# Splitting the table load of a fused attention and 4-bit FFN block in two, and turning one table earlier

### What is the reference?

```python
def _dequant(qweight, scales, qzeros, g_idx):       # w[k,n] = s[g_idx[k],n] * (w4[k,n] - (z4[g_idx[k],n] + 1))
    ...
def xattn(key, value, query):
    sim = einsum('ncs,nds->ncd', key, query) * key.shape[1] ** (-0.5)
    return einsum('ncd,nds->ncs', softmax(sim, axis=1), value)
def ffn(x):
    return (silu(x @ Wg) * (x @ Wu)) @ Wd           # Wg, Wu: 512 x 1376, Wd: 1376 x 512, dequantised
x = x + tanh(g_xattn[0]) * xattn(ctx, ctx, layernorm(x))
x = x + tanh(g_ffn[0])   * ffn(layernorm(x))
```

### Which lines change?

The array of tables is cut in two. The columns that the first chunk needs (24 scale columns of the short chunk, the row numbers of the gate and up one-hots, the gates, two unpacking constants, the 8 gate and up indices: 68 columns) become `first_in`, loaded by ScalarE's queue ahead of all of ScalarE's work. The other 153 columns stay `tables_in`, which SyncE's queue now issues behind the two loads of the first chunk's words, where before it stood ahead of them. The two tables of group counts (40 columns) go away; the index steps use constants instead, and are done for gate and up at the start and for down ahead of its own one-hots.

VectorE does the short chunk's scale remainder, the index steps and the third part of the layout ahead of the statistics of `x`; the remainder of the other columns comes behind weight tile 0, as an instruction of its own. GpSimd lays the short chunk's scales out ahead of three clears, and the long chunk's once the probabilities are made. TensorE turns table 0 ahead of the scores, into bank 6 of PSUM in place of bank 4.

```diff
+N_GU_IDX = 2 * KT
+DOWN_SCALES = BLOCKS * GD
+C_ROW_D = 0
+C_LEFT_GU = C_ROW_D + ROWS
+C_SHIFT_FOUR, C_SHIFT_ALL, C_NIBBLE = range(C_LEFT_GU + 2, C_LEFT_GU + 5)
+C_DOWN_IDX = C_NIBBLE + 1
+C_SCALES = C_DOWN_IDX + PICKS
+C_FIRST = C_SCALES + DOWN_SCALES + LONG_COLS
+C_ROW_GU = C_FIRST + GU_COLS - LONG_COLS
+C_GATES = C_ROW_GU + ROWS
+C_SHIFT, C_NIBBLES = C_GATES + 2, C_GATES + 3
+C_GU_IDX = C_NIBBLES + 1
+T_COLS = C_GU_IDX + N_GU_IDX
...
-        table_ps = [halves[4][:, 0], halves[3][:, 0], halves[1][:, 0], halves[1][:, 1], halves[3][:, 0], halves[3][:, 1], halves[1][:, 1]]
+        table_ps = [halves[6][:, 0], halves[3][:, 0], halves[1][:, 0], halves[1][:, 1], halves[3][:, 0], halves[3][:, 1], halves[1][:, 1]]
...
             sp.dma_start(x[:, :], x_in).then_inc(x_loaded, 16)
-            sp.dma_start(table_words[:, :], tables_in).then_inc(tables_loaded, 16)
             sp.wait_ge(x_loaded, 16)
             for gu in range(2):
                 sp.dma_start(words[0][:, gu, :], words_in[0][:, gu, :]).then_inc(first_words_loaded[gu], 16)
+            sp.dma_start(table_words[:, 0:C_FIRST], tables_in).then_inc(tables_loaded, 16)
             sp.dma_start(zq[:, :, :], zeros_in).then_inc(zeros_loaded, 16)
...
             pool.memset(to_turn[:, :, :, :].rearrange("p u j r -> p (u j r)").bitcast(I32), 0).then_inc(turn_cleared, 1)
+            pool.wait_ge(first_loaded, 16)
+            pool.wait_ge(turn_cleared, 1)
+            pool.tensor_copy(gu_rows(0, short_units), four_times(high_half(scales[:, short_cols]), GI)).then_inc(short_placed, 1)
+            pool.wait_ge(scale_step, 1)
+            pool.tensor_copy(gu_rows(1, short_units), four_times(high_half(scale_left[:, short_cols]), GI)).then_inc(short_placed, 1)
             pool.memset(zeros_to_turn[:, :, :, :].rearrange("p s b r -> p (s b r)").bitcast(I32), 0).then_inc(turn_cleared, 1)
...
-            pool.wait_ge(tables_loaded, 16)
-            pool.wait_ge(turn_cleared, 1)
-            pool.tensor_copy(gu_rows(0, short_units), four_times(high_half(scales[:, short_cols]), GI)).then_inc(short_placed, 1)
-            pool.wait_ge(scale_step, 1)
-            pool.tensor_copy(gu_rows(1, short_units), four_times(high_half(scale_left[:, short_cols]), GI)).then_inc(short_placed, 1)
             pool.wait_ge(ctx_mean_made, 1)
             pool.tensor_scalar(ctx_neg[:, :], ctx[:, :], -1.0, ctx_mean, ALU.mult, ALU.add).then_inc(ctx_centred, 1)
-            for n, source in enumerate((scales, scale_left)):
-                pool.tensor_copy(gu_rows(n, long_units), four_times(high_half(source[:, long_cols]), GI)).then_inc(scales_placed, 1)
             pool.wait_ge(hot_made, 1)
...
+            pool.wait_ge(probs_made, 1)
+            pool.wait_ge(tables_loaded, 16)
+            pool.tensor_copy(gu_rows(0, long_units), four_times(high_half(scales[:, long_cols]), GI)).then_inc(scales_placed, 1)
+            pool.wait_ge(rest_step, 1)
+            pool.tensor_copy(gu_rows(1, long_units), four_times(high_half(scale_left[:, long_cols]), GI)).then_inc(scales_placed, 1)
...
-            def group_step(n):
+            def group_step(n, at, cols, groups, step):
+
+                source = table_words[:, at:at + cols.stop - cols.start]
                 if n == 0:
-                    dve.scalar_tensor_tensor(out=index[:, 0, :], in0=idx, scalar=0.0, in1=tables[:, C_GROUPS:C_GROUPS + N_IDX],
-                                             op0=ALU.is_lt, op1=ALU.mult).then_inc(index_step, 1)
+                    dve.tensor_scalar(index[:, 0, cols], source, 0.0, float(groups), ALU.is_lt, ALU.mult).then_inc(step, 1)
...
+            dve.wait_ge(first_loaded, 16)
+            dve.tensor_tensor(scale_left[:, short_cols], scales[:, short_cols], high_half(scales[:, short_cols]), ALU.subtract).then_inc(scale_step, 1)
+            group_step(0, C_GU_IDX, gu_picks, GI, index_step)
+            group_step(1, C_GU_IDX, gu_picks, GI, index_step)
+            dve.wait_ge(scale_step, 1)
+            dve.wait_ge(turn_cleared, 1)
+            last_parts(short_units, short_cols, short_placed)
+            group_step(2, C_GU_IDX, gu_picks, GI, index_step)
             dve.wait_ge(x_loaded, 16)
             bn_stats(0, x[:, :])
             bn_aggr(0)
             dve.wait_ge(moments_made, 1)
             dve.wait_ge(ident_d_made, 1)
             dve.tensor_scalar(mean_diag[:, :], ident_d[:, :], moments[:, 0, 0:1], None, ALU.mult).then_inc(mean_diag_made, 1)
-            dve.wait_ge(tables_loaded, 16)
-            dve.tensor_tensor(scale_left[:, :], scales, high_half(scales), ALU.subtract).then_inc(scale_step, 1)
-            group_step(0)
-            group_step(1)
-            dve.wait_ge(scale_step, 1)
-            dve.wait_ge(turn_cleared, 1)
-            last_parts(short_units, short_cols, short_placed)
-            group_step(2)
             one_hots()
...
             unpack(words[0][:, 0, :], first_words_loaded[0])
-            for n in (0, 1, 2, 3):
+            weight(0)
+            dve.wait_ge(tables_loaded, 16)
+            dve.tensor_tensor(scale_left[:, 0:short_cols.start], scales[:, 0:short_cols.start], high_half(scales[:, 0:short_cols.start]),
+                              ALU.subtract).then_inc(rest_step, 1)
+            for n in (1, 2, 3):
                 weight(n)
+            dve.wait_ge(rest_step, 1)
             last_parts(long_units, long_cols, scales_placed)
...
             for n in (16, 17, 18):
                 weight(n)
+            for n in range(3):
+                group_step(n, C_DOWN_IDX, down_picks, GD, down_index_step)
             down_one_hots()
...
         def _(act):
+            act.dma_start(table_words[:, C_FIRST:T_COLS], first_in).then_inc(first_loaded, 16)
             act.wait_ge(half_pow_made, 1)
...
-            act.wait_ge(tables_loaded, 16)
+            act.wait_ge(first_loaded, 16)
             act.activation(tanhs[:, :], tables[:, C_GATES:C_GATES + 2], ACT.Tanh).then_inc(tanhs_made, 1)
...
             pe.matmul(spread_ps, ctx_mean.broadcast_to([P, P]), ident[:, :], start=True, stop=True).then_inc(spread, 1)
 
+            pe.wait_ge(ident_b_made, 1)
+            pe.wait_ge(short_placed, 3)
+            turn_tables((0,))
             for t in range(KT):
...
             pe.matmul(score_ps, mean_diag[:, :], ctx_means[:, :], start=False, stop=True).then_inc(scored, 1)
 
-            pe.wait_ge(ident_b_made, 1)
-            pe.wait_ge(short_placed, 3)
-            turn_tables((0,))
             turn_tables((1,))
```

More of the change, by code:

```diff
@@ L107, in build_program @@
     ctx_in = dram("ctx_in", [P, D], F32)
-    tables_in = dram("tables_in", [P, T_COLS], I32)
+    first_in = dram("first_in", [P, T_COLS - C_FIRST], I32)
+    tables_in = dram("tables_in", [P, C_FIRST], I32)
     zeros_in = dram("zeros_in", [P, 2, GU_COLS], I32)
@@ L127, in build_program @@
         scales = tables[:, C_SCALES:C_SCALES + COLS]
-        idx = table_words[:, C_IDX:C_IDX + N_IDX]
         scale_left = sb("scale_left", [P, COLS], F32)
@@ L181, in build_program @@
         x2T_ps = [x2T_bank[0], x2T_bank[1], x2T_bank[2][:, 0:P], x2T_bank[2][:, P:2 * P]]
-        halves = [psum[:, bank].bitcast(BF16).rearrange("p (s n) -> p s n", s=2) for bank in range(6)]
-        table_ps = [halves[4][:, 0], halves[3][:, 0], halves[1][:, 0], halves[1][:, 1], halves[3][:, 0], halves[3][:, 1], halves[1][:, 1]]
+        halves = [psum[:, bank].bitcast(BF16).rearrange("p (s n) -> p s n", s=2) for bank in range(7)]
+        table_ps = [halves[6][:, 0], halves[3][:, 0], halves[1][:, 0], halves[1][:, 1], halves[3][:, 0], halves[3][:, 1], halves[1][:, 1]]
         pick_gu_ps = halves[5][:, 0, 0:2 * P]
@@ L217, in build_program @@
         short_units, long_units = slice(LONG_UNITS, GU_UNITS), slice(0, LONG_UNITS)
-        short_cols, long_cols = slice(LONG_COLS, GU_COLS), slice(0, LONG_COLS)
-        (first_table, x_loaded, ctx_loaded, tables_loaded, zeros_loaded, down_loaded, stored) = (sem(n) for n in (
-            "first_table", "x_loaded", "ctx_loaded", "tables_loaded", "zeros_loaded", "down_loaded", "stored"))
+        down_cols, long_cols, short_cols = slice(0, DOWN_SCALES), slice(DOWN_SCALES, DOWN_SCALES + LONG_COLS), slice(DOWN_SCALES + LONG_COLS, COLS)
@@ L222, in build_program @@
+        (first_table, x_loaded, ctx_loaded, first_loaded, tables_loaded, zeros_loaded, down_loaded, stored) = (sem(n) for n in (
+            "first_table", "x_loaded", "ctx_loaded", "first_loaded", "tables_loaded", "zeros_loaded", "down_loaded", "stored"))
         first_words_loaded = [sem("gate_words_loaded"), sem("up_words_loaded")]
         words_loaded = [None] + [sem(f"words{c}_loaded") for c in range(1, 3)]
-        (ident_made, mean_diag_made, ident_d_made, ident_b_made, index_step, hot_made, hot_down_made, sum_hot_made, down_hot_made, half_pow_made) = (sem(n) for n in (
-            "ident_made", "mean_diag_made", "ident_d_made", "ident_b_made", "index_step", "hot_made", "hot_down_made", "sum_hot_made", "down_hot_made", "half_pow_made"))
```

(52 more changed lines are left out.)

### Where does the old version spend its time?

How to read it: one execution, slowest core, us unless ns; L and a number is a source line. 1 busy time by engine, 2 the same in 40 slices (tenths; PEclk the granted TensorE clock), 3 DMA queues, 4 the chain that set the end, 5 groups by cost and what they waited for, 6 DMA issues and landing times.

```text
span 51.5 us, 1004 instructions; the slowest of 8 cores (51.0 to 51.5 us)
## 1 busy us (share of the span) xinstructions
PE 46.6 (90%) x242; PEld 28.6 (55%) x242; DVE 35.1 (68%) x76; ACT 22.4 (44%) x46; POOL 20.3 (39%) x50
## 2 busy tenths in 40 slices
PE   1999896999999999999999999999999999999800
PEld 1767685694584655142452453352477888888400
DVE  0003688899993899598899999994598997310420
ACT  0917956434629399273491627097440004002000
POOL 3798399900278915867001972008080000000000
PEclk9999999999999999999999999999999999999999
DMA  0095499899983000000000000000000000000032
GB/s 0 2 352 154 71 247 157 248 302 293 315 269 131 24 0 0 0 6 0 0 0 0 0 0 0 0 0 0 13 0 0 0 0 0 0 0 0 0 118 86
DMA packets 1753, 3.59 MB, mean 70 GB/s; under 512 B 202, under 2 KB 1098, under 8 KB 1620
## 3 DMA queue, kind: packets, MB, share of 16 engines
q1 hardware_dynamic: 1604, 3.46, 23.8%
q10 hardware_dynamic: 144, 0.07, 0.5%
HBM read 3.27 MB, written 0.26 MB: 69 GB/s over the span
## 4 chain that ended last, share of the span: by engine, by line
PE 77%; DMA 8%; DVE 4%; issue 2%; SPq 2%; DVEq 1%
PE psum L724 39%; PE psum L745 18%; DMA table_words<-tables_in 8%; PE psum L694 4%; PE psum L683 2%; PE psum L739 2%; PE psum L710 2%; PE psum L790 2%; PE psum L690 2%; DVE hot_gu L385 2%; PE psum L732 1%; PE psum L810 1%; SPq L250 1%; PE psum L826 1%; DVE y L557 1%
## 5 line engine op out<-in xcount | busy, mean ns | idle before, releaser
L724 PE MATMUL psum<-w,x2T 128*128 128x512 f32 (+2 forms) x48 | 21.5, 568 | 0.0
L724 PEld LDWEIGHTS psum<-w,x2T 128*128 128x128 f32 x48 | 8.0, 189 | 6.4 <-issue 5.7
L419 DVE SCALAR_TENSOR_TENSOR w<-words,psum 128x512 f32<-128x512 uint8 (+1 forms) x19 | 11.0, 621 | 0.8 <-PE psum L694 0.6
L745 PE MATMUL psum<-w_down,hiddenT 128*128 128x266 f32 (+1 forms) x40 | 9.5, 386 | 0.0
L745 PEld LDWEIGHTS psum<-w_down,hiddenT 128*128 128x128 f32 x40 | 7.3, 190 | 1.8 <-issue 0.7
L427 DVE SCALAR_TENSOR_TENSOR w_down<-down_words,psum 128x512 f32<-128x512 uint8 (+1 forms) x9 | 5.6, 683 | 1.4 <-PE psum L690 1.3
L276 POOL TENSOR_TENSOR w<-pool_words,pool_scales 128x512 f32<-128x512 bf16 (+1 forms) x5 | 5.5, 1104 | 2.0 <-ACT pool_scales L580 1.6
L580 ACT ACTIVATE pool_scales<-psum 128x512 f32<-128x512 f32 (+1 forms) x7 | 4.0, 573 | 5.2 <-PE psum L694 4.2
L363 DVE BATCH_NORM_STATS2 stats<-x 128x6 f32<-128x512 f32 x2 | 1.4, 694 | 5.8 <-DMA x<-x_in 4.8
L279 POOL TENSOR_TENSOR w_down<-pool_words,pool_scales 128x512 f32<-128x512 bf16 x2 | 2.3, 1165 | 5.2 <-ACT pool_scales L580 5.2
L675 PE MATMUL psum<-const-bfloat16-1.0 128*128 128x256 bf16 x14 | 3.1, 418 | 1.1 <-PEq L101 1.1
(11 more groups left out here) (120 smaller groups left out, 63.8 us busy)
## 6 DMA issues: line engine op xcount, KB each, us to landing
words<-words_in SPq DMA_DIRECT2D x2, 512.0 KB, 7.0
down_words<-down_in SPq DMA_DIRECT2D x1, 1024.0 KB, 10.3
words<-words_in SPq DMA_DIRECT2D x2, 176.0 KB, 2.9
ctx<-ctx_in SPq DMA_DIRECT2D x1, 256.0 KB, 3.0
x<-x_in SPq DMA_DIRECT2D x1, 256.0 KB, 3.2
table_words<-tables_in SPq DMA_DIRECT2D x1, 130.5 KB, 4.3
out<-y SPq DMA_DIRECT2D x1, 128.0 KB, 1.9
zq<-zeros_in SPq DMA_DIRECT2D x1, 88.0 KB, 4.2
```

The lines of the kernel that those rows point to most:

```text
L419: dve.scalar_tensor_tensor(out=w_gu[c][gu][:, t, 0:WIDTH[c]], in0=byte(words[c][:, gu, :], t), scalar=-CENTRE, in1=gather_bank(n)[:, 0:WID ...
L724: mm = pe.matmul(psum[:, acc_bank[c][gu], 0:width], x2T[:, t, :], w_gu[c][gu][:, t, 0:width], start=(t == 0), stop=(t == KT - 1), skip_gro ...
L745: return pe.matmul(down_ps[half][:, 0:width], hiddenT[:, i, :] if stationary is None else stationary, w_down[:, i, at:at + width], start=( ...
```

### How long did it take before?

| | |
|---|---|
| measured, median of 2 | 53.12 us (53.09 to 53.15) |
| profiled execution, its own time | 53.02 us |
| span of the profiled core | 51.5 us (cores 51.0 to 51.5) |
| TensorE matmul busy | 46.6 us, 90% of the span |
| VectorE busy | 35.1 us, 68% |
| ScalarE busy | 22.4 us, 44% |
| GpSimd busy | 20.3 us, 39% |
| share of the chain: TensorE | 77% |
| share of the chain: the load of the tables | 8% |

### What was predicted before the run?

The prediction took TensorE's almost gapless stream from the attention product on as the bound, so its start counts. Its terms, 53.12 - 0.75 + 0.1, were given as 52.45 us, expected between 52.0 and 53.0.

### Faster or slower?

Slower: a run takes 1.7% more time than it did.

The changed kernel is slower: 54.14 us against 53.23 us, a ratio of 1.0168 (95% interval 1.0143 to 1.0194).

What follows compares the result with a forecast made beforehand.

Steps and rivals of the forecast that it cites:

- what was taken off for the new work: VectorE's extra instruction behind weight tile 0, about 0.3 us, and three later index steps: 0.1 us taken off the gain.
- the gain at the start: Scaling of the scores can start at about 7.5 in place of 8.29 us, product near 9.55: 0.75 us gained.
- What bounds the kernel: From the attention product at 10.29 us to the end, TensorE runs almost without a gap; its earlier start counts.
- The way to a slower kernel: Tables' rest lands at 12.5 us, VectorE stalls before tiles 1 to 3, gathers begin at 14.3, not 12.80: 54.6 us.

### Why was the prediction wrong?

The forecast was 52.45 us (its own terms, 53.12 - 0.75 + 0.1, add up to 52.47); the kernel took 54.14, against 53.23 before. The main cause of the measured slowdown: work that the split of the tables left behind the softmax now stands in VectorE's way, and from the start of the attention product to the start of the last four matmuls of the output, the stretch, core 0 needs 38.13 us in place of 37.36. With two of these pieces of work moved to where VectorE is idle, the stretch took 37.52 us and the ratio to the kernel before fell from 1.0168 to 1.0033. Two terms of the forecast missed by about as much: what was taken off for the new work, and the gain at the start.

**What bounds the kernel: right.** From the attention product on TensorE is almost without a gap, so a later start or a new gap goes straight into the time. The gaps that came did so, 0.18, 0.30 and 0.29 us in a row.

**The gain at the start, forecast 0.75 us: the mechanism was right, the size was not.** The forecast said that the scaling of the scores, which stood behind the one-hots on VectorE at 8.29 us, could start when the scores are there, and that the scores would end where they did. On the core that it was read from, core 0, the product started at 9.56 in place of 10.29 us, 0.73 sooner. That this is so near 0.75 is partly luck: the scaling came 0.54 us sooner, at 7.75, and the rest is the softmax behind it, where VectorE's last step took 0.35 us in place of 0.55, which the forecast did not have. And only that core had so much to gain. The one-hots before, on core 0 and then on core 1, with GpSimd's instruction beside them:

```profile
7.40 0.69 POOL L310 TENSOR_SCALAR ctx_neg<-ctx,small 128x512 f32<-128x512 f32 x1
...
7.59 0.78 DVE L385 TENSOR_TENSOR hot_gu<-index,table_words 128x256 bf16<-128x256 f32 x1
```

```profile
7.40 0.43 DVE L385 TENSOR_TENSOR hot_gu<-index,table_words 128x256 bf16<-128x256 f32 x1
...
7.58 0.81 POOL L310 TENSOR_SCALAR ctx_neg<-ctx,small 128x512 f32<-128x512 f32 x1
```

On core 0 GpSimd began first and the one-hots took 0.78 us; on the other seven cores they began first and took 0.42 or 0.43. So the scaling started at 7.62 to 8.14 us there, 0.15 to 0.67 sooner than on core 0. On five of them this was 0.20 to 0.23 us behind the end of the scores, about as on every core after the change (0.19 to 0.24), so earlier one-hots could gain nothing there. Nor did the scores stay: in the two profiled executions they ended at 7.63 us in the mean of the cores before and at 7.86 after, and on the slowest core at 8.54 in place of 7.48. The product started at 9.94 us in the mean before and at 9.88 after, on the latest core at 10.29 and at 10.55.

Over the executions the gain can be had as a remainder. In the mean of the cores, the span less the stretch is 51.33 - 37.36 = 13.97 us before and 51.87 - 38.13 = 13.74 after, 0.23 us less. On the slowest core, which sets the time, it is 0.09 us less (51.70 - 37.36 = 14.34, 52.38 - 38.13 = 14.25).

**What was taken off for new work, forecast 0.1 us: the step that failed.** It measured 0.77 us. The forecast named VectorE's new instruction behind weight tile 0, the scale remainder of the other columns, and took it to be nearly hidden, since tile 3 was ready ahead of the second group of gathers before. It was ready 0.37 us ahead (the four tiles end at 10.62 + 1.81 = 12.43, the gathers begin at 12.80), and a new instruction of 0.26 us with its waits made these gathers 0.18 us late behind the product; weight tile 7, which GpSimd makes behind the unpacking of the zeros that VectorE now does later, cost 0.30 us more. With the rest of the tables loaded early and the remainder done while VectorE waits for the exponentials, the 0.18 us and 0.12 of the 0.30 were gone; the other 0.17 or so stay with a copy on GpSimd that takes 0.59 us in place of 0.34. By the rows VectorE's next unpacking now starts 0.14 us ahead of that copy, where it had been 0.52 us ahead, since VectorE idles for 0.33 us ahead of weight tiles 4 to 6; no run tried this. The three index steps for down were mentioned and given no price of their own. VectorE on core 0 after the change:

```profile
27.13 0.17 DVE L379 TENSOR_SCALAR index<-table_words 128x12 f32<-128x12 int32 x1
27.40 0.17 DVE L382 TENSOR_TENSOR index<-index,table_words 128x12 f32<-128x12 f32 x1
27.67 0.17 DVE L385 TENSOR_SCALAR index<-index 128x12 f32<-128x12 f32 x1
27.95 0.56 DVE L398 TENSOR_TENSOR hot_down<-index,table_words 128x384 bf16<-128x384 f32 x1
```

They hold 27.95 - 27.13 = 0.82 us of VectorE for 0.51 us of busy time, because each waits for the one before. The one-hots for down that read them were in time: TensorE took them up at 30.09 us. The bill came 8 us later: the gathers for tiles 28 to 31 waited for VectorE's tiles, 0.29 us. With these steps alone moved, that wait went and the stretch took 37.84 us.

**The way to a slower kernel that the forecast named: not the cause, though the wait exists.** It let the rest of the tables land at 12.5 us and the second gathers begin 1.5 us late. GpSimd, which waits for these tables, starts on them at 9.61 us on core 0 and at 11.21 at the latest, on core 4, and the second gathers began 2.68 to 2.81 us behind the product on all cores, in place of 2.50 to 2.67. With the three index steps alone moved, one core did wait for them, and its second gathers came 3.08 us behind the product:

```profile
11.41 0.27 DVE L508 TENSOR_TENSOR scale_left<-table_words 128x104 f32<-128x104 f32 x1 [0.30 <-DMA table_words<-tables_in]
```

**The early load as such is not the main cause.** With a load of this size alone added to the kernel before, the stretch stayed at 37.37 us and the ratio was 1.0008 (0.9957 to 1.0058). It may still delay the start: the last packet of `x` ended at 4.40 us in the mean of the cores before, at 4.80 with the load alone and at 4.59 in the changed kernel, in one profiled execution of each.

**Nor is it the early turn of table 0.** With it put back behind the scores, on top of the two repairs, the cores' mean span stayed 51.19 us. It can cost some 0.3 us on a core whose transposes of `x` are slow: on the slowest core of the changed kernel, where they took 1.06 us, the scores began 1.54 us behind the start of these transposes, and at most 1.31 us behind it on such cores where table 0 comes behind.

**A part outside the span, which the forecast didn't have.** The measured time is longer than the slowest core's span by 1.51 to 1.58 us before and by 1.64 to 1.83 after (means 1.55 and 1.76), 0.21 us more. It is there in all kernels made from the changed one (1.60 to 1.88) and not in the kernel before with the load alone (1.49 to 1.57). Merging two of the new semaphores into others left it at 1.71 to 1.78. One difference goes with it: behind the end of the span, by 1.7 to 2.0 us, a load of 8 KB of instructions shows in the DMA records of every core of these kernels, and of no core of the kernel before or of the one with the load alone. What makes the part longer stays open. The sum is then 0.77 - 0.09 + 0.21 = 0.89 of the 0.91 us measured; since the 0.09 is a remainder, the sum only says that nothing is left out.

### What carries over to other kernels?

A small instruction moved or added on an engine that looks idle in places costs time wherever a later product of that engine has less slack than the instruction takes with its waits, so follow the engine's order to the next point where the busy engine reads from it, also 8 us on. Put the remains of a split load where the engine is seen to wait for something else (here 0.49 us for the exponentials and 0.89 us for a group of gathers); here that brought the ratio from 1.0168 to 1.0033, which is no gain yet. A gain read from one core's row should be held against the same row on the others: a row of 0.78 us was 0.42 or 0.43 on seven of eight cores, and the time goes by the slowest core.

### What did the runs show of the hardware?

VectorE's one-hots and GpSimd's centring of `ctx`, which read different tiles, lengthen each other by who comes first: 0.78 us for the one-hots where GpSimd began 0.19 us sooner, and 0.80 or 0.81 us in place of 0.69 for GpSimd where VectorE did. The Trainium skill, page "SBUF — State Buffer", section "SBUF: two separate sides", says that the two engines share a pair of ports as an exclusive lock, held for a whole instruction by whichever starts first, where the VectorE instruction reads two inputs in SBUF, as the one-hots do; this trace agrees on who waits. In size the second was lengthened by less than the overlap: by 0.36 us of 0.50 on core 0, by 0.11 or 0.12 us of some 0.25 for GpSimd on the others.

TensorE's first transposes take two lengths at the same granted clock of 1.00, the higher of its two levels: the four of `ctx` took 1.09 us on core 3 of the kernel after and 0.63 us on core 7. Core 3's scores ended 1.1 us later than core 7's, of which its later `ctx` (matmuls at 4.78 and 4.28 us) is half a microsecond:

```profile
4.78 1.09 PE L766 MATMUL psum<-ident,ctx 128*128 128x128 f32 x4 [0.53 <-DMA ctx<-ctx_in]
```

```profile
4.28 0.63 PE L766 MATMUL psum<-ident,ctx 128*128 128x128 f32 x4
```

The Trainium skill, page "TensorE: Matmul & The Clock Gate", section "Part 1: The HAM clock gate (the "warmup" mystery)", says that the array runs at 1.2 GHz until it has been busy and then at 2.4 GHz; the lengths would fit that, but the granted clock in the rows is 1.00 for both, so no run here shows it.

VectorE has a gap at a fixed place in its order. Counted in its records, semaphore waits included, the 60th began 0.45 or 0.46 us behind the 59th on every core of all eight kernels. Before the change, and with the load alone, the 59th is a weight tile of 0.51 us, which covers the gap. In the changed kernel and those made from it three more records stand ahead, the 59th is a step of 0.27 us in the unpacking of the zeros, and VectorE idles for 0.32 to 0.34 us. What makes the gap is not shown.
